# Scores without a scaled query, and router logits made transposed: a layer of gated attention and a routed feed-forward on eight cores

## The chip, the cores and the metric

The kernel runs on the 8 cores of one Trainium2 chip. Each core has its own 512 tokens (8 sequences of 64) and all of the weights; the cores exchange nothing. The time is the device time of the slowest core, in microseconds (us). All records here and below are of one profiled execution, those of core 7, its slowest core, unless another is named.

## The reference, cut to what matters

```python
# x: (64, 64, 128); attention with one head of width 8, tiled 16 times; then a routed feed-forward
x = x + tanh(g_xattn[0]) * xattn(layernorm(x), ctx, ctx, mask, Wq, bq, Wk, bk, Wv, bv, Wout, bout)
x = x + tanh(g_ffn[0]) * ffn(layernorm(x), router_w, correction_bias, up_w, down_w, shared_up_w, shared_down_w)

def xattn(query, key, value, mask, ...):
    q = query @ Wq + bq;  k = key @ Wk + bk;  v = value @ Wv + bv        # width 8
    scores = einsum('bqd,bkd->bqk', q, k) / sqrt(128)
    scores = (scores - mean) / (std(ddof=1) + 1e-8)                      # over the 64 keys
    attn = softmax(scores + where(mask, -1e-32, 0))
    return tile(attn @ v, (1, 1, 16)) @ Wout + bout

def ffn(x, ...):
    logits = x @ router_w.T                                              # 64 experts
    scores = sigmoid(logits);  sfc = scores + correction_bias
    # 8 groups of 8: keep the 4 groups with the largest sum of their top 2, then the top 8 experts
    tw = scores[top 8] / sum * 2.5
    routed = sum over e of combine[:, e] * (relu(x @ up_w[e])**2 @ down_w[e])   # I_MOE = 64
    return routed + relu(x @ shared_up_w)**2 @ shared_down_w                    # I_SHARED = 256
```

## The kernel before, in words

All five engines have orders written out by hand, with semaphores between them; no scheduler moves anything. Tokens are in four tiles of 128 (`NT`), in two halves of 256 columns (`HALF`).

**Attention.** TensorE transposes `x_s` and makes `kT_ps` and `yT_ps` (keys, and queries before the normalization); ScalarE copies both out. GpSimd turns the variance into `rstd1` by a power. TensorE spreads `rstd1` over 32 rows (`r_ps`), VectorE makes `qT` of `r_ps`, `yT` and the bias column, and eight small matmuls make the scores `su_ps`. VectorE takes their mean and variance (`bn_stats`, `bn_aggr`), GpSimd the root (`sigma`), VectorE `rz`, `shift` and the scaled scores `z_s`; ScalarE the exponentials `p_e`, VectorE the normalized `p_n`, TensorE its transposes `pT_ps`, ScalarE and VectorE a half each of the copy `pT`. `attention` multiplies with the value tiles `vw`; its first call (`x2h_ps`) adds to `cmat @ xT`, so that the sum is the residual with its mean removed.

**Split numbers.** Everything behind is done in a 32-bit format that is split in a high and a low part. `x_hi` and `x_lo` (ScalarE, VectorE, a half each time) are the parts of the residual, `up_hi` and `up_lo` those of the up weights. ScalarE makes `up_hi` piece by piece (`up_high(p)`), GpSimd makes most of `up_lo` (`up_low(p)`), VectorE one piece. `dn_hi` comes by a DMA that GpSimd issues, `dn_lo` by GpSimd's arithmetic.

**Router.** `logit_products` makes the logits as `lg_ps`, tokens on partitions: `x_hi` or `x_lo` is the stationary side, the 64 columns of `rw_hi` or `rw_lo` stream. `sums_of_squares` gives the variance `v2`, GpSimd `rstd2`; VectorE multiplies (`logit`), ScalarE takes the sigmoid (`score`), and a chain of small VectorE operations picks the groups and experts (`comb`).

**Feed-forward.** 34 units of 128 hidden rows, in 17 pairs j. `up_product(j)` is 6 matmuls of 512 columns into one of three PSUM slots; ScalarE does relu and square; VectorE multiplies with the weights (`gated`); of the pairs 4 to 15 GpSimd issues a DMA that makes the high part (`high`), VectorE the low part (`low`); `down_product(j)` accumulates. Ten up products come first (`AHEAD`), with `attention_out` behind the second, `shared_weights` behind the third and `routed_weights` behind the seventh; from there on up and down products alternate. GpSimd's order behind the router is: `rstd2`, then a wait for the first gated pair (`s_g[0]`), then three DMAs for `dn_hi`, four `up_low`, and the `dn_low` and `high` steps.

## Time and profile before

| | |
|---|---|
| median of 3 runs | 85.78 us (85.22 to 87.53) |
| the profiled execution | 86.43 us |
| its span on the slowest core (core 7) | 84.4 us; the eight spans are 82.8 to 84.4 us |
| TensorE busy | 73.9 us, 88% of the span |
| VectorE busy | 58.5 us, 69% |
| ScalarE busy | 47.4 us, 56% |
| GpSimd busy | 30.4 us, 36% |
| mean granted clock of TensorE | 0.918 to 0.919 on every core |

The span runs from the first to the last instruction of a core; 2.0 us of the profiled execution lie around it. Busy shares are means over stages with different limits: in the first 20 us no engine is busy for long and the next instruction waits for the last result, then TensorE works without a gap, and at the end VectorE does.

### The profile page before, as it was taken

What the parts mean: (1) busy time and instruction counts of PE and PEld (TensorE: products, weight loads), DVE (VectorE), ACT (ScalarE), POOL (GpSimd) and SP (SyncE); (2) the same over time, 40 slices, a digit from 0 to 9 for tenths busy, and PEclk for the clock granted to TensorE, in tenths of its full rate; (3) what the DMA queues carried; (4) which work ended last, traced back from release to release, by engine and by line L of the source; (5) the groups of instructions that cost most, each with busy time, mean ns of one, the idle gap of its engine ahead of it and who ended that gap; (6) DMA issues with size and microseconds to landing.
All of it is one profiled execution on the core that took longest, in us unless ns stands there. A gap on an engine that the chain in (4) does not pass through costs nothing.

```text
span 84.3 us, 1090 instructions; the slowest of 8 cores (82.8 to 84.4 us)
## 1 busy us (share of the span) xinstructions
PE 73.9 (88%) x332; PEld 53.6 (64%) x332; DVE 58.5 (69%) x137; ACT 47.4 (56%) x71; POOL 30.4 (36%) x46
## 2 busy tenths in 40 slices
PE   6999993069999999999999999999999977777960
PEld 2275671049999788888885665668888744446840
DVE  2162386872203698999654579999999999999360
ACT  0615354745960399899999988459669940000000
POOL 6006127926002100004996999942222222200000
PEclk9999999955555589999999999999999999999999
DMA  1869999999400000000599442659756666660003
GB/s 20 262 104 241 192 262 296 272 309 356 175 0 0 4 4 0 0 0 0 140 216 237 154 169 88 249 198 356 282 181 231 249 249 249 249 249 0 0 0 124
DMA packets 4613, 13.41 MB, mean 159 GB/s; under 512 B 768, under 2 KB 1280, under 8 KB 4608
## 3 DMA queue, kind: packets, MB, share of 16 engines
q0 software_dynamic: 2160, 7.87, 28.2%
q1 hardware_dynamic: 2016, 5.01, 21.1%
q10 hardware_dynamic: 432, 0.48, 2.4%
q14 instruction: 3, 0.02, 0.1%
q8 instruction: 2, 0.03, 0.1%
HBM read 6.80 MB, written 0.26 MB: 84 GB/s over the span
## 4 chain that ended last, share of the span: by engine, by line
DVE 36%; PE 22%; issue 20%; DMA 12%; POOL 5%; ACT 1%; DVEq 0%; POOLq 0%; ACTq 0%
DVE g_lo L620 11%; DMA dn_hi<-in_dn 8%; PE banks L728 4%; DVE own L613 4%; DVE up_raw L613 4%; DMA g_hi<-own 4%; PE banks L891 3%; PE banks L807 2%; PE banks L856 2%; PE banks L877 2%; PE banks L885 2%; POOL dn_lo L331 2%; DVE z_s L579 2%; DVE own L611 1%; PE banks L833 1%
## 5 line engine op out<-in xcount | busy, mean ns | idle before, releaser
L833 PE MATMUL banks<-x_hi,up_hi 128*128 128x512 f32 x34 | 16.5, 486 | 0.0
L613 DVE TENSOR_TENSOR own<-own,banks 128x1024 f32<-128x1024 f32 x11 | 13.3, 1214 | 4.2 <-ACT own L484 4.2
L480 ACT ACTIVATE own<-banks 128x1024 f32<-128x1024 f32 x13 | 13.0, 1034 | 3.1 <-PE banks L839 3.0
L834 PE MATMUL banks<-x_hi,up_lo 128*128 128x512 f32 x34 | 14.3, 422 | 0.0
L839 PE MATMUL banks<-x_lo,up_hi 128*128 128x512 f32 x34 | 14.3, 426 | 0.0
L484 ACT ACTIVATE own<-own 128x1024 f32<-128x1024 f32 x13 | 13.5, 1063 | 0.0
L620 DVE TENSOR_TENSOR g_lo<-own,g_hi 128x1024 fp32r<-128x1024 f32 x8 | 12.6, 1581 | 0.1
L318 POOL TENSOR_TENSOR up_lo<-up_raw,up_hi 128x512 fp32r<-128x512 f32 (+1 forms) x8 | 9.5, 1223 | 2.5 <-ACT up_hi L417 2.0
L877 PE MATMUL banks<-g_lo,dn_hi 128*128 128x512 f32 x24 | 7.9, 410 | 2.4 <-DVE g_lo L620 2.4
L873 PE MATMUL banks<-g_hi,dn_hi 128*128 128x512 f32 x24 | 9.5, 394 | 0.0
L874 PE MATMUL banks<-g_hi,dn_lo 128*128 128x512 f32 x24 | 9.4, 392 | 0.0
L834 PEld LDWEIGHTS banks<-x_hi,up_lo 128*128 128x128 f32 x34 | 7.0, 205 | 2.2 <-issue 1.0
L833 PEld LDWEIGHTS banks<-x_hi,up_hi 128*128 128x128 f32 x34 | 7.0, 205 | 2.2 <-ACT up_raw L480 0.5
L331 POOL TENSOR_TENSOR dn_lo<-dn_raw,dn_hi 128x512 fp32r<-128x512 f32 x6 | 7.6, 1292 | 0.7 <-DMA dn_hi<-in_dn 0.7
L839 PEld LDWEIGHTS banks<-x_lo,up_hi 128*128 128x128 f32 x34 | 6.8, 204 | 1.6
L865 PE MATMUL banks<-own,dn_raw 128*128 128x512 f32 x16 | 7.5, 591 | 0.0
L877 PEld LDWEIGHTS banks<-g_lo,dn_hi 128*128 128x128 f32 x24 | 4.2, 188 | 4.8 <-DVE g_lo L620 4.1
L396 POOL DMA_DIRECT2D g_hi<-own x8 | 4.4, 545 | 6.7 <-DVE own L613 6.7
L388 POOL DMA_DIRECT2D dn_hi<-in_dn x3 | 1.8, 609 | 11.3 <-DVE own L611 11.3
L873 PEld LDWEIGHTS banks<-g_hi,dn_hi 128*128 128x128 f32 x24 | 4.5, 188 | 1.1
L874 PEld LDWEIGHTS banks<-g_hi,dn_lo 128*128 128x128 f32 x24 | 4.5, 188 | 1.0
L417 ACT CAST up_hi<-up_raw 128x512 fp32r<-128x512 f32 (+1 forms) x9 | 5.1, 593 | 0.0
(149 smaller groups left out, 110.8 us busy)
## 6 DMA issues: line engine op xcount, KB each, us to landing
g_hi<-own POOLq DMA_DIRECT2D x8, 512.0 KB, 3.0
dn_raw<-in_dn SPq DMA_DIRECT2D x4, 512.0 KB, 12.4
g_hi<-up_raw POOLq DMA_DIRECT2D x4, 512.0 KB, 2.9
dn_hi<-in_dn POOLq DMA_DIRECT2D x3, 512.0 KB, 7.5
up_raw<-in_up SPq DMA_DIRECT2D x2, 512.0 KB, 7.6
up_raw<-in_up SPq DMA_DIRECT2D x1, 640.0 KB, 9.8
up_raw<-in_up SPq DMA_DIRECT2D x2, 256.0 KB, 4.0
x_s<-in_x_tok SPq DMA_DIRECT2D x1, 256.0 KB, 3.3
```

The lines of the kernel that those rows point to most:

```text
L318: eng.tensor_tensor(up_lo[:, UP_PIECES[p], :], up_raw[:, UP_PIECES[p], :], up_hi[:, UP_PIECES[p], :].bitcast(F32), ALU.subtract).then_inc( ...
L331: eng.tensor_tensor(dn_lo[:, at, :], dn_raw[:, DN_PIECES[p], :], dn_hi[:, at, :].bitcast(F32), ALU.subtract).then_inc(s_dnlo[p], 1)
L480: act.activation(act_t[j], h_ps[SLOT_OF[j]], ACT.Relu).then_inc(s_relu, 1)
L484: act.activation(act_t[j], act_t[j], ACT.Square).then_inc(s_sq, 1)
L613: dve.tensor_tensor(act_t[j], act_t[j], weight.unsqueeze(1).to_broadcast([P, PAIR, NTOK]), ALU.mult).then_inc(s_g[j], PAIR)
L620: dve.tensor_tensor(g_lo[j % NG_T][:], act_t[j], g_hi[j % NG_T][:].bitcast(F32), ALU.subtract).then_inc(s_lo, 1)
L833: pe.matmul(h, up_hi[:, i, :], x_hi[:], start=True, stop=False)
L834: pe.matmul(h, up_lo[:, i, :], x_hi[:], start=False, stop=False)
L839: ins = pe.matmul(h, up_hi[:, i, :], x_lo[:], start=False, stop=True)
L873: pe.matmul(o_ps, dn_hi[:, i - SPLIT.start, :], hi, start=False, stop=False)
L874: pe.matmul(o_ps, dn_lo[:, i - SPLIT.start, :], hi, start=False, stop=False)
L877: ins = pe.matmul(o_ps, dn_hi[:, i - SPLIT.start, :], g_lo[j % NG_T][:, k, :], start=False, stop=(i == SPLIT.stop - 1))
```

## The change: what it does, and the diff

The description speaks of the same scores and order with transposed logits; beside `before.py` the diff holds more than that. (1) The scores no longer need a scaled query: `su_ps` is the product of `kT` with the unscaled `yT`, `b_ps` (new, eight matmuls) is the bias column times `kT`, ScalarE copies it to `b_s`, and VectorE forms `z_s = su * rstd1 + b` in four operations. Mean and variance come from that, and `z_s` is scaled in place. `r_ps`, `q_m` and `qT` are gone. (2) Orders: both `cmat @ xT` products and the two weight products stand behind the scores; VectorE does the mask early, the small operations of the value path behind the variance, and the second value copy; `rw_lo` is made behind the `pT` copies; ScalarE makes `up_hi` 2 and 3 later; GpSimd's first four `up_low` wait for the normalized probabilities (`s_pn`) instead of `s_rz`, and its three `dn_hi` DMAs stand ahead of the wait for `s_g[0]`. VectorE's own `up_low` stands ahead of `v2`. (3) The logits: `rw_hi`, `rw_lo` stationary and all 512 tokens streaming, three matmuls into `lgT_ps` (64 partitions), a copy by VectorE into `lgT_s`, and four transposes into `lg_ps`. The sums of squares stand directly behind the three matmuls. PSUM banks of the attention stage are given out anew.

```diff
@@ psum @@
+        b_ps = banks[:, 0:NT, 0:SEQ]
-        su_ps = banks[:, 0:NT, 0:SEQ]
+        su_ps = banks[:, NT:2 * NT, 0:SEQ]
+        lgT_ps = banks[0:NE, 7, :]
...
@@ gpsimd @@
-            pool.wait_ge(s_rz, 1)
+            pool.wait_ge(s_pn, 2)
             for p in range(UP_LO_EARLY):
                 up_low(pool, p)
 
             pool.wait_ge(s_v2, 1)
             pool.tensor_tensor(rstd2[:], v2[:], neg_half[:], ALU.pow).then_inc(s_rstd2, 1)
-
-            pool.wait_ge(s_g[0], PAIR)
             for c, units in enumerate(DN_CHUNKS):
                 pool.dma_start(dn_hi[:, split(units), :], dn[:, units, :]).then_inc(l_dnhi[c], 16)
+
+            pool.wait_ge(s_g[0], PAIR)
...
@@ scalar @@
             act.copy(yT[:], yT_ps).then_inc(s_yT, 1)
+            act.wait_ge(s_bp, 1)
+            act.copy(b_s[:], b_ps).then_inc(s_b, 1)
...
-            values(0)
-            up_high(2)
+            act.copy(rw_hi[:], par("rwT")).then_inc(s_rwhi, 1)
...
-            values(1)
+            act.wait_ge(s_vwp, 1)
+            act.copy(vw[:, 0:2, :], vw_ps[0]).then_inc(s_vw0, 1)
...
-            up_high(3)
+            up_high(2)
...
+            up_high(3)
+            up_high(4)
             act.preload_act_table_set("sigmoid_and_others")
-            up_high(4)
             up_high(5)
...
@@ vector @@
-            dve.tensor_tensor(q_m[:], r_ps, yT[:], ALU.mult).then_inc(s_qm, 1)
-            dve.wait_ge(s_qm, 1)
-            dve.tensor_scalar(qT[:], q_m[:], b_col[:, 0:1], None, ALU.add).then_inc(s_qT, 1)
+            dve.wait_ge(s_su, 1)
+            dve.wait_ge(s_b, 1)
+            dve.wait_ge(s_rstd1, 1)
+            for t in range(NT):
+                dve.scalar_tensor_tensor(out=z_s[:, t, :], in0=su_ps[:, t, :], scalar=rstd1[:, t:t + 1],
+                                         in1=b_s[:, t, :], op0=ALU.mult, op1=ALU.add).then_inc(s_s, 1)
...
+            dve.wait_ge(s_vwp, 2)
+            dve.tensor_copy(vw[:, 2:4, :], vw_ps[1]).then_inc(s_vw1, 1)
...
+            dve.wait_ge(s_rwhi, 1)
+            dve.tensor_tensor(rw_lo[:], par("rwT"), rw_hi[:].bitcast(F32), ALU.subtract).then_inc(s_rwlo, 1)
...
+            dve.wait_ge(s_lgTp, 1)
+            dve.tensor_copy(lgT_s, lgT_ps).then_inc(s_lgT, 1)
+            up_low(dve, UP_LO_EARLY)
...
@@ tensor @@
-            def logit_products(tiles, x_part, rw_part, first, last):
-
-                for t in tiles:
-                    ins = pe.matmul(lg_ps[:, t, :], x_part[:, tile(t)], rw_part[:], start=(first and t == 0),
-                                    stop=(last and t == NT - 1))
-                return ins
+            def logits_transposed():
+
+                for k in range(2):
+                    pe.wait_ge(s_xhi, 2)
+                    pe.matmul(lgT_ps, (rw_hi, rw_lo)[k][:], x_hi[:], start=(k == 0), stop=False)
+                pe.wait_ge(s_xlo, 2)
+                pe.matmul(lgT_ps, rw_hi[:], x_lo[:], start=False, stop=True).then_inc(s_lgTp, 1)
+
+            def logit_transposes():
+
+                pe.wait_ge(s_lgT, 1)
+                for t in range(NT):
+                    ins = pe.transpose(lg_ps[:, t, :], lgT_s[:, tile(t)], ident[0:NE, 0:NE])
+                ins.then_inc(s_lg, 1)
...
             pe.wait_ge(s_rwlo, 1)
-            for i in range(2):
-                pe.wait_ge(s_xhi, i + 1)
-                logit_products(range(2 * i, 2 * i + 2), x_hi, rw_hi, i == 0, False)
-                logit_products(range(2 * i, 2 * i + 2), x_hi, rw_lo, False, False)
+            logits_transposed()
+            sums_of_squares()
             up_high_x(0)
-            pe.wait_ge(s_xlo, 2)
-            logit_products(range(NT), x_lo, rw_hi, False, True).then_inc(s_lg, 1)
+            logit_transposes()
             up_high_x(1)
-            sums_of_squares()
             for i in range(PAIR):
                 up_low_x(i)
```

Three places of the order, each before and then changed. First TensorE, from the router on; `ctxT_v` holds the squares there, and `ctxT` the copied logits.

```order
L891 MATMUL banks<-rw_hi,x_hi 128x64 x2
L891 MATMUL banks<-rw_lo,x_hi 128x64 x2
L891 MATMUL banks<-rw_hi,x_hi 128x64 x2
L891 MATMUL banks<-rw_lo,x_hi 128x64 x2
L833 MATMUL banks<-x_hi,up_hi 128x512
L834 MATMUL banks<-x_hi,up_lo 128x512
L891 MATMUL banks<-rw_hi,x_lo 128x64 x4
L833 MATMUL banks<-x_hi,up_hi 128x512
L834 MATMUL banks<-x_hi,up_lo 128x512
L885 MATMUL banks<-ones_col,ctxT_v 128x1 x4
L839 MATMUL banks<-x_lo,up_hi 128x512 x2
```

```order
L897 MATMUL banks<-x_hi,rw_hi 64x512
L897 MATMUL banks<-x_hi,rw_lo 64x512
L899 MATMUL banks<-x_lo,rw_hi 64x512
L890 MATMUL banks<-ones_col,ctxT_v 128x1 x4
L838 MATMUL banks<-x_hi,up_hi 128x512
L839 MATMUL banks<-x_hi,up_lo 128x512
L905 MATMUL banks<-ident,ctxT 128x64 x4
L838 MATMUL banks<-x_hi,up_hi 128x512
L839 MATMUL banks<-x_hi,up_lo 128x512
L844 MATMUL banks<-x_lo,up_hi 128x512 x2
```

Twelve small matmuls became three wide ones and four transposes; the sums of squares (L885, now L890) moved ahead of all up products.

Second, GpSimd between the root of the variance and the first gated pair.

```order
L377 TENSOR_TENSOR sigma<-sc_mv,pos_half 128x4 [waits s_smv]
L318 TENSOR_TENSOR up_lo<-up_raw,up_hi 128x512 [waits s_uphi0,l_up0,s_rz]
L318 TENSOR_TENSOR up_lo<-up_raw,up_hi 128x512 [waits s_uphi1,l_up1]
L318 TENSOR_TENSOR up_lo<-up_raw,up_hi 128x512 [waits s_uphi2,l_up2]
L318 TENSOR_TENSOR up_lo<-up_raw,up_hi 128x512 [waits s_uphi3,l_up2]
L384 TENSOR_TENSOR rstd2<-v2,neg_half 128x4 [waits s_v2]
L388 DMA dn_hi<-in_dn 128x1024 [waits s_g0]
L388 DMA dn_hi<-in_dn 128x1024 x2
L318 TENSOR_TENSOR up_lo<-up_raw,up_hi 128x512 [waits s_uphi5,l_up3]
```

```order
L379 TENSOR_TENSOR sigma<-sc_mv,pos_half 128x4 [waits s_smv]
L320 TENSOR_TENSOR up_lo<-up_raw,up_hi 128x512 [waits s_uphi0,l_up0,s_pn]
L320 TENSOR_TENSOR up_lo<-up_raw,up_hi 128x512 [waits s_uphi1,l_up1]
L320 TENSOR_TENSOR up_lo<-up_raw,up_hi 128x512 [waits s_uphi2,l_up2]
L320 TENSOR_TENSOR up_lo<-up_raw,up_hi 128x512 [waits s_uphi3,l_up2]
L386 TENSOR_TENSOR rstd2<-v2,neg_half 128x4 [waits s_v2]
L388 DMA dn_hi<-in_dn 128x1024 x3
L320 TENSOR_TENSOR up_lo<-up_raw,up_hi 128x512 [waits s_uphi5,l_up3,s_g0]
```

The four pieces wait for `s_pn` in the place of `s_rz`, and the DMAs no longer wait for `s_g0`.

Third, VectorE from the normalization of x to the scaled scores.

```order
L530 TENSOR_SCALAR ve<-mv 128x4 [waits s_mv1]
L534 TENSOR_TENSOR q_m<-banks,yT 128x128 [waits s_rp,s_yT]
L536 TENSOR_SCALAR qT<-q_m,b_col 128x128 [waits s_qm]
L539 TENSOR_SCALAR m_mean<-m_sum 128x1 [waits s_m]
L541 TENSOR_SCALAR m2<-m2,m_mean 128x128 [waits s_mmean]
L543 TENSOR_SCALAR bias_o<-banks,pb_s,tg 128x1 [waits s_bop]
L547 BN_STATS sc_stats<-banks 128x6 [waits s_su]
L547 BN_STATS sc_stats<-banks 128x6 x3
L549 MEMSET carrier 128x1 [waits s_sst]
L551 BN_AGGR sc_mv<-sc_stats 128x2 x4
L554 COPY bias_c<-banks 128x1 [waits s_bcp]
```

```order
L529 TENSOR_SCALAR ve<-mv 128x4 [waits s_mv1]
L532 TENSOR_SCALAR mask_t<-mask_u8 128x256 [waits l_mask]
L538 SCALAR_TENSOR_TENSOR z_s<-banks,rstd1,b_s 128x64 [waits s_rstd1,s_b,s_su]
L538 SCALAR_TENSOR_TENSOR z_s<-banks,rstd1,b_s 128x64 x3
L541 MEMSET carrier 128x1 [waits s_s]
L543 BN_STATS sc_stats<-z_s 128x6 x4
L545 MEMSET carrier 128x1 [waits s_sst]
L547 BN_AGGR sc_mv<-sc_stats 128x2 x4
L550 TENSOR_SCALAR m_mean<-m_sum 128x1 [waits s_m]
L552 TENSOR_SCALAR m2<-m2,m_mean 128x128 [waits s_mmean]
L554 TENSOR_SCALAR bias_o<-banks,pb_s,tg 128x1 [waits s_bop]
```

The scaling by `rstd1` moved from before the score matmuls to behind them, and the value path's small operations from ahead of the statistics to behind them.

## Rows read from the trace of the kernel before

**Rows 1.** Timeline of the end: start, duration, engine, line, tiles, shapes, [idle before <-releaser].

```profile
62.87 1.03 ACT L480 ACTIVATE own<-banks 128x1024 f32<-128x1024 f32 x1 [0.81 <-PE banks L839]
...
64.94 1.22 DVE L613 TENSOR_TENSOR up_raw<-up_raw,banks 128x1024 f32<-128x1024 f32 x1 [0.42 <-ACT up_raw L484]
...
76.28 2.35 DVE L620 TENSOR_TENSOR g_lo<-own,g_hi 128x1024 fp32r<-128x1024 f32 x2
```

**Rows 2.** Windows: stretch, length, busy time of each engine, granted clock, DMA share, GB/s.

```profile
14.00:17.00 3.00, 0.64 (x3) 0.21 (x2) 2.64 (x7) 2.69 (x11) 3.00 (x3) 1.00 0.94 271
...
29.00:32.00 3.00, 3.00 (x15) 2.58 (x15) 2.50 (x15) 2.93 (x5) 0.00 (x0) 0.72 0.01 3
32.00:64.00 32.00, 32.00 (x130) 23.39 (x129) 25.99 (x57) 27.00 (x31) 18.53 (x20) 1.00 0.49 156
```

**Rows 3.** The page: granted clock of TensorE in tenths, 40 slices of 2.11 us.

```profile
PEclk9999999955555589999999999999999999999999
```

**Rows 4.** Timeline of the attention stage, same columns as Rows 1.

```profile
7.41 0.27 ACT L428 COPY yT<-banks 128x128 f32<-128x128 f32 x1
...
10.00 0.52 PE L779 MATMUL banks<-kT,qT 32*64 32x64 f32 x16
...
11.00 0.61 DVE L547 BATCH_NORM_STATS2 sc_stats<-banks 128x6 f32<-128x64 f32 x4
...
12.11 1.04 POOL L377 TENSOR_TENSOR sigma<-sc_mv,pos_half 128x4 f32<-128x4 f32 x1 [3.47 <-DVE sc_mv L551]
...
13.65 3.72 POOL L318 TENSOR_TENSOR up_lo<-up_raw,up_hi 128x512 fp32r<-128x512 f32 x3 [0.50 <-DVE rz L563]
13.68 1.26 DVE L566 SCALAR_TENSOR_TENSOR shift<-sc_mv,rz 128x4 f32<-128x4 f32 x1
13.81 0.59 ACT L442 COPY vw<-banks 128x512 f32<-128x512 f32 x1 [2.25 <-PE banks L795]
...
14.86 0.85 DVE L571 SCALAR_TENSOR_TENSOR z_s<-banks,rz,mask_t 128x64 f32<-128x64 f32 x4
...
16.23 1.28 DVE L579 TENSOR_TENSOR z_s<-p_e,rden 128x128 f32<-128x128 f32 x1
...
17.62 0.29 DVE L579 TENSOR_TENSOR z_s<-p_e,rden 128x128 f32<-128x128 f32 x1
...
18.08 0.69 DVE L583 COPY pT<-banks 64x128 f32<-64x128 f32 x2 [0.17 <-PE banks L800]
...
18.52 2.05 PE L807 MATMUL banks<-pT,vw 128*128 128x128 f32 x8
...
20.61 0.47 ACT L462 ACTIVATE x_hi<-banks,bias_c 128x256 fp32r<-128x256 f32 x1 [0.32 <-PE banks L807]
```

**Rows 5.** Chain that ended last, from the router on: start, duration, what.

```profile
20.57 1.75 PE banks L891 x8
...
23.33 0.69 PE banks L891 x4
...
25.04 1.50 PE banks L885 x8
...
27.60 0.43 PE banks L833
...
30.16 1.20 PE banks L807 x8
31.36 0.24 PE banks L833
...
32.75 0.44 PE banks L901 x4
```

**Rows 6.** Timeline of the routing, and of GpSimd behind it, same columns as Rows 1.

```profile
28.35 0.42 DVE L603 TENSOR_TENSOR logit<-banks,rstd 128x256 f32<-128x256 f32 x1
...
39.27 1.29 DVE L611 TENSOR_TENSOR own<-own,banks 128x512 f32<-128x512 f32 x2 [0.42 <-PE banks L909]
...
39.15 1.81 POOL L388 DMA_DIRECT2D dn_hi<-in_dn  x3 [11.33 <-DVE own L611]
```

More of the change, by code:

```diff
@@ L200, in build @@
         logit = sb("logit", [P, NT, NE])
+        lgT_s = ctxT[0:NE, :]
         score = sb("score", [P, NT, NE])
@@ L291, in build @@
         s_x2c, s_xhi, s_xlo, s_xsq = (sem(f"s_{n}") for n in ("x2c", "xhi", "xlo", "xsq"))
-        s_ss, s_v2, s_rsq, s_rsqg, s_rstd2, s_lg, s_logit, s_score, s_route, s_comb = (sem(f"s_{n}") for n in (
-            "ss", "v2", "rsq", "rsqg", "rstd2", "lg", "logit", "score", "route", "comb"))
+        s_ss, s_v2, s_rsq, s_rsqg, s_rstd2, s_lgTp, s_lgT, s_lg, s_logit, s_score, s_route, s_comb = (sem(f"s_{n}") for n in (
+            "ss", "v2", "rsq", "rsqg", "rstd2", "lgTp", "lgT", "lg", "logit", "score", "route", "comb"))
         s_wshp, s_wsh, s_wrtp = (sem(f"s_{n}") for n in ("wshp", "wsh", "wrtp"))
@@ L570, in _ @@
             for t in range(NT):
-                dve.scalar_tensor_tensor(out=z_s[:, t, :], in0=su_ps[:, t, :], scalar=rz[:, t:t + 1],
+                dve.scalar_tensor_tensor(out=z_s[:, t, :], in0=z_s[:, t, :], scalar=rz[:, t:t + 1],
                                          in1=mask_t[:, t, :], op0=ALU.mult, op1=ALU.add).then_inc(s_z, 1)
@@ L759, in _ @@
             ins.then_inc(s_yTp, 1)
[L761 to L770 removed]
+            pe.wait_ge(s_kT, 1)
             pe.wait_ge(s_col, 1)
[L772 to L775 removed]
             for t in range(NT):
@@ L796, in _ @@
                 ins.then_inc(s_vwp, 1)
+            pe.wait_ge(s_m, 1)
+            pe.wait_ge(s_bias, 1)
             for i in range(2):
```

84 lines of the change are left out of this document (38 added, 46 removed).

## The prediction

> **What bounds the kernel now.** I read the timeline of the end first, then walked back. VectorE ends the kernel: from the multiplication that starts at 64.94 to the last low part at 78.6 its operations stand end to end, one each 1.13 us, and TensorE adds its last products behind it [rows 1]. That multiplication had waited 0.42 us for ScalarE's square, and the ReLU ahead of that square had waited 0.81 us for an up product [rows 1]. So the tail has a fixed length, and starts when TensorE has finished its last up product, at 62.8. In the windows TensorE is busy for 32.00 of the 32.00 us from 32 to 64, and for 3.00 of the 3.00 before [rows 2]. The chain says the same from 20.57 on: no piece in it is a wait [rows 5]. Two things therefore set the end: when TensorE begins this unbroken stretch, and how much work at which clock it holds. Nothing that only frees VectorE, ScalarE or GpSimd between 35 and 62 us counts.
>
> The clock: from slice 9 of the page on, about 17 us, TensorE runs at 1.2 GHz [rows 3]. It had worked 0.64 of the 3 us from 14 to 17 [rows 2], waiting for the probabilities. Full speed, 2.4 GHz, is back at 30.68: the window from 29 to 32 has a mean of 0.72, and 3 x 0.72 is 1.68 us at 0.5 and 1.32 us at 1 [rows 2]. A pass of 512 columns costs 0.43 us before and 0.24 after [rows 5], so 1 us at the low clock wastes 0.45 us. It rose inside the stretch of 512-column passes that began when the sums of squares were done, at 26.5 [rows 5].
>
> **The attention stage.** I follow the chain to the first matmul of `attention`, at 18.52 before [rows 4].
>
> Scores: `b_ps` needs only keys and bias and goes behind `yT_ps`; `su_ps` needs `yT`, which is copied at 7.68 [rows 4]. Two groups of eight at 0.52 each [rows 4] give 7.45 to 8.45, ScalarE's new copy of 256 columns (0.47, by the same form of `x_hi` [rows 4]) lies beside the second. Four new VectorE operations at 0.21 (the form of `z_s` L571, 0.85 for four) end at 9.4, statistics 0.61 and aggregation 0.45 at 10.5. Before, the statistics began at 11.00 and GpSimd's root at 12.11 [rows 4]: now 10.5, a gain of **1.6**. The new order costs some of it back: `bias_c` stands ahead of `sig_e` on VectorE and waits for TensorE, where both `cmat @ xT` products now precede it, to about 11.8: **-0.3**.
>
> Stretched operations: `shift` has 4 elements and took 1.26 us, while GpSimd's three `up_lo` ran from 13.65; the first `p_n` took 1.28 and its twin 0.29 [rows 4]. Each ended with a GpSimd piece of 1.24 us. The pieces now wait for both `p_n`, so both operations shrink: **1.0** and **1.0**. The first `p_n` is then ready at 14.1 (before 17.5). What is late next: TensorE is in the value products until 14.5, so the transposes are at 14.6 and 15.0. VectorE then has a copy that ScalarE had (0.59 [rows 4]), from 14.8 to 15.4, ahead of its `pT` copies (0.35 each): **-0.7** with the wait for the value products. `attention` starts at 15.85, a gain of 2.67, near the terms' sum of 2.6. The copy costs its whole 0.6, as nothing hides it here.
>
> `rw_lo` now has to share the time with the pieces on GpSimd (14.8 to 18.5). By the two stretched rows it waits for the end of one piece, 17.3, and is there at 17.5. The router needs it at 18.4, when the second half of `x_hi` is ready (before: 20.61 + 0.47 [rows 4], less 2.67), so nothing is lost. ScalarE's later `up_hi` 2 and 3 are there at 16.2 and 20.1; GpSimd's fourth piece ends at 21.4, and TensorE wants that one only after 30 us.
>
> **From the router on.** Before, TensorE ran from 20.57. Now it ends `attention` at 17.9 and waits for all of `x_hi` to 18.4: +0.5. Twelve products of 64 columns, 1.75 + 0.69 [rows 5], go; three passes of 512 at 0.43 come: 2.44 - 1.29, **-1.15**. That the output uses 64 partitions should save nothing; the bounds are 0.43 each and half of it, I keep 0.43. Four transposes come. No row has this shape. The nearest are four of 128 columns at full clock, 0.44 [rows 5], so 0.44 is the lower bound for the half clock; `attention`'s matmuls with their weight loads, 2.05 for eight [rows 4], bound it above by 1.0. I take twice the 0.44, **+0.9**. The copy of `lgT` (0.6) hides under the sums of squares (1.50 [rows 5]) and the first two up passes; without them TensorE would wait for it. Net +0.25. Before, the second `attention` ended at 31.36, its last 0.68 us at full clock, so at the low clock throughout it would have been 32.0; now that is 32.0 - 2.67 + 0.25 = 29.6.
>
> `v2` needs the squares at 21.2; VectorE has its `up_lo` piece ahead of it, which waits for GpSimd's fourth, so `v2` is there at 22.2, `rstd2` at 23.3, `logit` at 23.4 (before 28.35 [rows 6]). This gain of 5 is not the kernel's: `comb` is early, but the first multiplication with routed weights waits for TensorE's transposes of them, as it did for 0.42 us at 39.27 [rows 6]. It counts 0, and is cover for the added steps.
>
> The clock: the last small group, the transposes, ends at 23.1, and 512-column passes follow to 27.7; before, that stretch began at 26.5. So I expect full speed about 3.5 us earlier too, near 27.2. Up to 29.6 this makes 2.4 us into 1.3. The second `attention` ends at 28.5, where before it ended at 31.36 [rows 5]: a gain of **2.9**.
>
> **GpSimd's DMAs.** Three issues, 1.81 us [rows 6], move to 23 us, where DMA is idle (share 0.01 at 29 to 32 [rows 2]) and GpSimd waits anyway; SP's queue is not passed. GpSimd then finishes its pieces, on which the ReLUs of pairs 10 to 13 wait, some 5 us earlier. All of it hides under TensorE: 0.
>
> **Sum.** 2.9 us off TensorE's stretch, the tail unchanged: span 84.4 - 2.9 = 81.5, profiled execution 86.43 - 2.9 = 83.5. The median shown is 0.65 below the profiled one: 85.78 - 2.9 = **82.9**.
>
> **Rivals.**
>
> 1. *The clock returns when it did, at 30.7.* For: the new order breaks the dense stretch twice more (transposes, `attention`). Against: by the price above the breaks fall ahead of the stretch and behind it. 3.5 us more at the low clock cost 1.6: 84.5. The Trainium skill ("TensorE: Matmul & The Clock Gate", Part 4: PE-mode transpose) says that a transpose does not count as busy for the clock, which speaks for this rival, as the change puts four of them among the first up passes; by it the time would be this one's. The trace of before has no stretch that shows it: the transposes at 32.75 ran at full clock and it stayed up [rows 3, 5].
> 2. *The clock does not fall.* For: the idle stretch of 3 us before the transposes shrinks to short pieces. Against: TensorE still does little from 14.5 to 18.4. From 18.4 to 27.2 all passes would be fast, 8.8 x 0.45 = 4.0, but TensorE then stands at the routed weights, which are ready at 32.7 (before used at 38.8): the gain is capped near 6, time 79.8. It needs all eight cores, as the slowest counts.
> 3. *`rw_lo` waits out all of GpSimd's pieces*, not one. It is there at 18.75, and `x_lo` behind it at 19.8 in the place of 19.25, and with it the squares: 0.6 lost, 83.5. For: the pieces stand end to end. Against: `shift` got in after the first of three [rows 4].
> 4. *Slower: the low clock holds on.* If attention, the shared weights' transposes and the routed ones keep breaking the stretch, it may hold to 37. Each us beyond 27.2 costs 0.45; the gain is gone at 33.6, and 2% is lost at 37.5. To 37: 82.9 + 4.4 = 87.3. Against: up to there TensorE has up products at 1.4 us each (six passes of 0.24) between the breaks.
>
> **Numbers.** Forecast 0.66, its own range 82.0 to 83.9 (the transposes' bounds, and the clock's return a few tenths of a us to either side); rival 1 0.14; rival 2 0.08; rival 3 0.08; rival 4 0.04. The range over the cases is 80.9 to 84.8: it holds the forecast, rivals 1 and 3, and leaves out the others. 2% of 85.78 is 1.7 us, about what a measurement tells from no change, so faster means under 84.1: forecast, rival 3 and rival 2, 0.78 after a little is taken off for a gain just too small; within 2% 0.18; slower 0.04.
>
> **What would show it.** `sigma` near 10.5; `shift` near 0.2 us; the first `attention` matmul near 15.9; three `lgT` passes of 0.43 from 18.4; transposes under 1.0 in all; full clock near 27; the second `attention` ending near 28.5; no gap on TensorE from there to 61; the same tail of 1.13 us steps from 62.0. A gap on TensorE ahead of `comb`'s transposes, or of a down product, would prove the sum wrong, and so would ScalarE falling behind TensorE in the ReLUs.

## The result, and the profile after

| | before | changed |
|---|---|---|
| median | 86.19 us (4 runs, 85.22 to 87.53) | 81.46 us (4 runs, 80.49 to 85.98) |
| profiled execution | 86.43 us | 81.97 us |
| span of the slowest core | 84.4 us (core 7) | 80.1 us (cores 1 and 5) |
| spans of the eight cores | 82.8 to 84.4 us | 76.3 to 80.1 us |
| mean granted clock of the cores | 0.918 to 0.919 | 0.935 to 0.999 |

The ratio is 0.944, with an interval of 0.927 to 0.962, and the medians are 4.7 us apart. The median, 81.46, is inside the range over all cases (80.9 to 84.8), below the forecast's own (82.0 to 83.9), and 1.4 us under its number. The ratio is of 80.49 and 80.95 to 85.22 and 85.78: executions over 1.5% above the fastest of their kernel are left out of it, among them 85.98, in which one die stood at a granted clock of 0.84 to 0.87, and 81.97, the profiled one.

The first view to read is the list of cores. Before, all eight were alike; now they are not, in spans or in clocks:

```profile
core 0: 76.3 us, clock 0.975
core 1: 80.1 us, clock 0.935
core 2: 77.6 us, clock 0.997
core 3: 78.3 us, clock 0.977
...
core 7: 78.3 us, clock 0.989
```

From the page of core 1, TensorE's busy time and granted clock by slices (2.0 us each):

```profile
PE 70.6 (88%) x335; PEld 50.5 (63%) x335; DVE 57.7 (72%) x142; ACT 47.2 (59%) x71; POOL 30.3 (38%) x46
...
PEclk9999999755556999999999999999999999999999
```

[rows 3] had six slices of 5 and then an 8; here there are a 7, four slices of 5 and a 6. The next rows are windows of the changed kernel: first core 1 from 14 to 17, then core 1 and core 7 from 15.5 to 25.5 (length, busy time of PE, PEld, DVE, ACT and POOL, granted clock, DMA share, GB/s). They show that TensorE is busier in the three us that were nearly empty before, and that a core can be without the low stretch:

```profile
14.00:17.00 3.00, 2.11 (x9) 1.92 (x9) 1.51 (x5) 1.54 (x5) 2.78 (x3) 0.69 0.99 320
...
15.50:25.50 10.00, 9.34 (x32) 7.18 (x32) 5.69 (x19) 5.99 (x10) 6.47 (x7) 0.51 0.75 246
...
15.50:25.50 10.00, 9.28 (x55) 7.21 (x54) 6.76 (x27) 8.09 (x13) 6.47 (x7) 1.00 0.80 253
```

From 14 to 17 TensorE is busy for 2.11 us, before 0.64 [rows 2]. From 15.5 to 25.5 both cores are busy for nearly the same time, but with 32 matmuls at 1.2 GHz on one core and 55 at 2.4 GHz on the other.

**The attention stage,** timeline of the changed kernel, core 1 (start, duration, engine, line, tiles, shapes, [idle before <-releaser]):

```profile
8.16 0.86 DVE L538 SCALAR_TENSOR_TENSOR z_s<-banks,rstd,b_s 128x64 f32<-128x64 f32 x4 [1.14 <-POOL rstd L372]
...
10.15 1.01 POOL L379 TENSOR_TENSOR sigma<-sc_mv,pos_half 128x4 f32<-128x4 f32 x1 [1.57 <-DVE sc_mv L547]
...
11.69 0.16 DVE L564 SCALAR_TENSOR_TENSOR shift<-sc_mv,rz 128x4 f32<-128x4 f32 x1
11.81 0.87 DVE L569 SCALAR_TENSOR_TENSOR z_s<-z_s,rz,mask_t 128x64 f32<-128x64 f32 x4
...
13.19 0.29 DVE L577 TENSOR_TENSOR z_s<-p_e,rden 128x128 f32<-128x128 f32 x1
...
14.06 0.68 DVE L580 COPY vw<-banks 128x512 f32<-128x512 f32 x1
...
14.22 3.71 POOL L320 TENSOR_TENSOR up_lo<-up_raw,up_hi 128x512 fp32r<-128x512 f32 x3 [3.06 <-DVE z_s L577]
...
15.22 2.05 PE L812 MATMUL banks<-pT,vw 128*128 128x128 f32 x8 [0.69 <-DVE pT L584]
```

These answer to [rows 4]. `shift` takes 0.16 us, before 1.26; the first `p_n` (written over `z_s`) 0.29, before 1.28; GpSimd's pieces start behind both. The value copy on VectorE costs 0.68, and `attention` begins at 15.22.

**From the router on,** TensorE of core 1, at the low clock:

```profile
17.92 0.66 PE L897 MATMUL banks<-x_hi,rw_hi 128*64 128x512 f32 x1 [0.66 <-ACT x_hi L460]
...
19.23 1.70 PE L890 MATMUL banks<-ones_col,ctxT_v 128*128 128x1 f32 x8
...
21.92 0.69 PE L905 MATMUL banks<-ident,ctxT 64*128 64x64 f32 x4
...
24.84 0.63 PE L839 MATMUL banks<-x_hi,up_lo 128*128 128x512 f32 x1
...
25.26 0.46 PE L844 MATMUL banks<-x_lo,up_hi 128*128 128x512 f32 x1
...
26.26 1.05 PE L812 MATMUL banks<-pT,vw 128*128 128x128 f32 x8
```

And the same places on core 7, at 2.4 GHz throughout:

```profile
15.20 1.13 PE L812 MATMUL banks<-pT,vw 128*128 128x128 f32 x8 [0.69 <-DVE pT L584]
16.98 0.42 PE L897 MATMUL banks<-x_hi,rw_hi 128*64 128x512 f32 x1 [0.66 <-ACT x_hi L460]
...
19.55 0.46 PE L905 MATMUL banks<-ident,ctxT 64*128 64x64 f32 x4
...
22.37 1.05 PE L812 MATMUL banks<-pT,vw 128*128 128x128 f32 x8
```

On core 1 the clock rises at 25.4, during the pass that starts at 25.26: the passes before it took 0.63 us, this one 0.46, and those behind it 0.40. L812 stands there twice: first `attention` ahead of the router, which I call A1 below, then its second use in `attention_out`, A2, at 29.96 on core 7 before (the chain in [rows 5] counts it from the end of the matmul ahead, 30.16). Between them lies the whole change of the router, and the distance from A1 to A2 measures it: 11.04 us on core 1, 7.17 on core 7. Before, core 1 had 17.69 and 28.96, 11.27 apart.

Behind A2 the two kernels are the same. The tail of VectorE, core 1 of the changed kernel:

```profile
60.93 1.22 DVE L618 TENSOR_TENSOR up_raw<-up_raw,banks 128x1024 f32<-128x1024 f32 x1 [0.42 <-ACT up_raw L483]
...
72.27 2.35 DVE L625 TENSOR_TENSOR g_lo<-own,g_hi 128x1024 fp32r<-128x1024 f32 x2
```

It has the wait of 0.42 us and the durations of [rows 1], some 4.0 us earlier. From A2 to the end of the span core 1 takes 53.9 us in both kernels. So on this core the change is decided before A2. Core 7 alone differs behind it (22.37 to 78.3 is 55.9): its last addition on VectorE, at 73.17, is as early as core 0's, at 73.29, but its last output DMA landed after 3.7 us and that of core 0 after 1.7.

**Where the 4.46 us of the profiled executions went.** Slowest core before was core 7: A1 18.52, A2 29.96, end 84.4. Slowest core now is core 1: 15.22, 26.26, 80.1. A1 is 3.30 earlier, the distance 0.40 shorter, the way from A2 to the end 0.6 shorter (54.5 against 53.9: on core 7 A2 itself still ran at the low clock in part, 0.3, and the last output DMA landed 0.3 later), and 0.16 less lies around the span.

### The profile page after: what moved, and what is told of

Read it like the earlier page. It is cut to its first block, busy times and chain, and to the rows that moved or that the text cites. A ratio compares the mean times of both kernels' runs of the same rounds, so it can differ in the third digit from the quotient of the medians.

```text
span 80.1 us, 1104 instructions; the slowest of 8 cores (76.3 to 80.1 us)
## 1 busy us (share of the span) xinstructions
PE 70.6 (88%) x335; PEld 50.5 (63%) x335; DVE 57.7 (72%) x142; ACT 47.2 (59%) x71; POOL 30.3 (38%) x46
## 4 chain that ended last, share of the span: by engine, by line
PE 73%; DVE 16%; issue 3%; ACT 2%; POOL 1%; DVEq 0%; ACTq 0%; POOLq 0%
PE banks L838 11%; PE banks L839 11%; PE banks L844 10%; PE banks L870 9%; PE banks L882 6%; DVE g_lo L625 5%; PE banks L878 5%; PE banks L879 5%; PE banks L733 4%; PE banks L812 4%; DVE own L618 3%; PE banks L861 2%; PE banks L890 2%; ACT p_e L447 2%; PE banks L897 1%
## 5 line engine op out<-in xcount | busy, mean ns | idle before, releaser
L618 DVE TENSOR_TENSOR own<-own,banks 128x1024 f32<-128x1024 f32 x11 | 13.3, 1216 | 4.0 <-ACT own L483 4.0
L844 PE MATMUL banks<-x_lo,up_hi 128*128 128x512 f32 x34 | 13.8, 411 | 0.0
L483 ACT ACTIVATE own<-own 128x1024 f32<-128x1024 f32 x13 | 13.6, 1077 | 0.0
L625 DVE TENSOR_TENSOR g_lo<-own,g_hi 128x1024 fp32r<-128x1024 f32 x8 | 11.4, 1438 | 0.0
L618 DVE TENSOR_TENSOR up_raw<-up_raw,banks 128x1024 f32<-128x1024 f32 x4 | 4.9, 1220 | 1.1 <-ACT up_raw L483 1.1
L479 ACT ACTIVATE up_raw<-banks 128x1024 f32<-128x1024 f32 x4 | 4.2, 1053 | 1.9 <-PE banks L844 1.9
```

Source lines behind the costliest of these rows:

```text
L479: act.activation(act_t[j], h_ps[SLOT_OF[j]], ACT.Relu).then_inc(s_relu, 1)
L483: act.activation(act_t[j], act_t[j], ACT.Square).then_inc(s_sq, 1)
L618: dve.tensor_tensor(act_t[j], act_t[j], weight.unsqueeze(1).to_broadcast([P, PAIR, NTOK]), ALU.mult).then_inc(s_g[j], PAIR)
L625: dve.tensor_tensor(g_lo[j % NG_T][:], act_t[j], g_hi[j % NG_T][:].bitcast(F32), ALU.subtract).then_inc(s_lo, 1)
L844: ins = pe.matmul(h, up_hi[:, i, :], x_lo[:], start=False, stop=True)
```

## The experiments

Each was timed in alternation with the kernel before on its chip, and not all on one chip, so runs are best compared by their ratios. "Low stretch" in the text is time at 1.2 GHz between about 14 and 31 us, from the granted clock in the trace.

| run | what | median us | ratio to before (interval) |
|---|---|---|---|
| e1 | changed, logits as before | 83.46 | 0.969 (0.965 to 0.974) |
| e2 | before, logits as changed | 86.03 | 0.998 (0.996 to 1.001) |
| e3 | changed, GpSimd's pieces early again | 85.74 | 0.995 (0.992 to 0.999) |
| e4 | before, GpSimd's pieces late | 85.32 | 0.985 (0.973 to 0.996) |
| e5 | changed, GpSimd's DMAs late again | 81.60 | 0.943 (0.927 to 0.959) |
| e6 | changed, idle matmuls in 4 places | 80.72 | 0.938 (0.935 to 0.941) |
| e7 | before, idle matmuls | 83.92 | 0.969 (0.961 to 0.978) |
| e9 | changed, idle matmuls in 3 late places | 80.30 | 0.929 (0.920 to 0.938) |
| e10 | e9, logit passes in halves | 80.41 | 0.932 (0.926 to 0.938) |
| e11 | e1 with late idle matmuls | 80.08 | 0.925 (0.916 to 0.933) |
| e12 | e9, a bias product later | 80.99 | 0.940 (0.934 to 0.946) |
| e13 | the changed kernel once more | 82.06 | not given (before 86.07) |

### e1: the changed kernel with the logits of before

```diff
-            pe.wait_ge(s_rwlo, 1)
-            logits_transposed()
-            sums_of_squares()
-            up_high_x(0)
-            logit_transposes()
-            up_high_x(1)
+            (the 12 small products in the order of before, sums of squares behind up_high_x(1))
```

> The changed kernel with the twelve 64-column logit products of before, in their old order (sums of squares behind the first up products again, no copy, no transposes). Theory A, the gain is the attention stage and the clock: the logits are worth next to nothing, 2.44 us of products against 1.29 of passes, 0.7 of transposes and 0.5 of waiting, so the time stays within 0.5 us of the changed kernel, 81.0 to 82.0. Theory B, the transposed logits themselves shorten TensorE's stretch, by 64-column products that waste the array and hold the clock down: at least 1.5 us of the gain goes, 83 or more, and the low clock lasts longer than in the changed kernel.

Measured: 83.46 us, 2.0 more than the changed kernel (81.46) and 2.7 less than before. So the logits, which the prediction priced at +0.25 us, are worth some 2 us, and only in this company. (The changed kernel's own executions fall into two groups, see e13: e1 is 1.4 us above the upper group and 2.3 to 3.0 above the lower.) The views that explain it are TensorE's timeline on core 4 (clock low):

```profile
15.28 2.04 PE L810 MATMUL banks<-pT,vw 128*128 128x128 f32 x8 [0.69 <-DVE pT L584]
17.17 0.60 PE L894 MATMUL banks<-rw_hi,x_hi 128*128 128x64 f32 x2
...
26.70 1.91 PE L810 MATMUL banks<-pT,vw 128*128 128x128 f32 x8
```

and on core 1 (clock full):

```profile
15.29 1.13 PE L810 MATMUL banks<-pT,vw 128*128 128x128 f32 x8 [0.98 <-DVE pT L584]
16.69 0.38 PE L894 MATMUL banks<-rw_hi,x_hi 128*128 128x64 f32 x2 [0.27 <-ACT x_hi L460]
...
21.79 1.05 PE L810 MATMUL banks<-pT,vw 128*128 128x128 f32 x8
```

At full clock A1 to A2 is 6.50 us, 0.67 shorter than with transposed logits (7.17). But these 0.67 us don't reach the end. Behind A2 the weights of the routed experts (`vw`) are transposed, on core 1 of e1 and then on core 0 of the changed kernel:

```profile
30.55 0.83 PE L912 MATMUL banks<-ident,vw 128*128 128x128 f32 x4 [0.27 <-DVE vw L702]
...
30.82 0.60 PE L922 MATMUL banks<-ident,vw 128*128 128x128 f32 x4
```

With the old logits TensorE waits there for VectorE's routing, and the next up product starts at 31.15, in the changed kernel at 31.18. Both cores had A1 at 15.3 and end at 76.3. So at full clock the two orders of the logits are worth the same to the kernel.

At the low clock A1 to A2 is 11.42 on core 4, where the low stretch is 13.65 us and reaches beyond A2, to 28.9. All four executions of e1 had a core with a mean clock of 0.895 to 0.916 and a span of 81.5 to 81.7 us. In the eleven executions of the changed kernel that e13 counts no mean clock is under 0.935.

### e2: the kernel before with the new logits alone

```diff
-            (12 small products between x_hi, x_lo and the up products)
+            logits_transposed()
+            sums_of_squares()
+            up_high_x(0)
+            logit_transposes()
+            up_high_x(1)
```

> The kernel before with the transposed logits alone: three passes, the copy, four transposes, sums of squares directly behind the passes; attention stage and GpSimd's order as before. Theory A: 85.5 to 86.2, no change, as TensorE still stands idle for 3 us before the transposes of the probabilities and falls to the low clock. Theory B: 84.5 or less, with full clock back some 3 us earlier, because the stretch of 512-column passes begins earlier.

Measured: 86.03 us, ratio 0.998. No effect that can be told from none. On the cores whose record is complete the clock is low for 10.2 us (17.5 to 27.8, core 0) or 13.65 us (14.8 to 28.5, core 2), and A1 to A2 is 11.1 to 11.8 us. By themselves they gain nothing. (Core 3 has a mean clock of 1.000 in the list of this run, yet its passes took 0.63 us until 30: it has no record of the clock until its first rise. The durations of passes are the safer reading.)

### e3 and e4: GpSimd's pieces

e3 is the changed kernel with the old wait, e4 the kernel before with the new one:

```diff
 e3 (gpsimd)
-            pool.wait_ge(s_pn, 2)
+            pool.wait_ge(s_rz, 1)
 e4 (gpsimd)
-            pool.wait_ge(s_rz, 1)
+            pool.wait_ge(s_pn, 2)
```

> The changed kernel with GpSimd's four low-part pieces released by rz again, ahead of the softmax. Theory A (contention): shift is back at 1.2 us and the first normalization at 1.3, the attention matmuls start 1.5 to 2 us later, and TensorE's idle time grows, so that the clock falls on more cores and for longer: 83.5 to 85. Rival: the value products and the copy on VectorE now set the start of attention, so the stretch hides beside them: under 82.2.

> The kernel before with one line changed: GpSimd's four low-part pieces wait for both normalized probabilities in the place of rz. Theory A (contention was on the chain of the softmax): shift 1.26 us and the first normalization 1.28 us fall to 0.2 and 0.3, the attention matmuls start 1.8 to 2.1 us earlier, and the time falls by 1.5 to 2.5 us: 83.7 to 84.7, with the clock falling as before or for a shorter time. Rival: ScalarE's value copies and up_hi pieces take the place of the stretch, or the pieces come too late for TensorE: within 0.7 us of before.

e3 measured 85.74 us, ratio 0.995: this one line takes nearly the whole gain away, more than was expected (83.5 to 85). Its timeline, core 6:

```profile
12.27 2.49 POOL L320 TENSOR_TENSOR up_lo<-up_raw,up_hi 128x512 fp32r<-128x512 f32 x2 [0.76 <-DVE rz L561]
12.30 1.25 DVE L564 SCALAR_TENSOR_TENSOR shift<-sc_mv,rz 128x4 f32<-128x4 f32 x1
13.47 1.95 DVE L569 SCALAR_TENSOR_TENSOR z_s<-z_s,rz,mask_t 128x64 f32<-128x64 f32 x4
14.93 0.35 ACT L447 ACTIVATE p_e<-z_s,shift 128x64 f32<-128x64 f32 x1 [3.88 <-DVE z_s L569]
...
17.96 0.55 PE L812 MATMUL banks<-pT,vw 128*128 128x128 f32 x1 [0.55 <-DVE pT L584]
```

`shift` waits out the first piece, and `z_s` takes 1.95 us in the place of 0.87. Before the change the same operation took 0.85 beside the same pieces [rows 4], because one of its inputs came from PSUM (`banks`); since the change both `z_s` and `mask_t` lie in SBUF. The Trainium skill ("SBUF — State Buffer", section "SBUF: two separate sides") says that a VectorE operation with two SBUF inputs and a GpSimd operation that reads SBUF exclude each other for a whole instruction, whichever comes first. These traces agree: 1.25 against 0.16 for four elements per partition, 1.95 against 0.87 for the four `z_s`, and 0.85 where one input is in PSUM. From `shift` to A1 it is 5.66 us here and 3.53 in the changed kernel; the contention would cost it 2.1. A1 stands at 17.0 to 18.0 on the eight cores, and the clock was low for 6.8 to 13.7 us on each.

e4 measured 85.32, ratio 0.985. Its timeline, core 0:

```profile
13.68 0.16 DVE L566 SCALAR_TENSOR_TENSOR shift<-sc_mv,rz 128x4 f32<-128x4 f32 x1
...
14.28 0.62 ACT L417 CAST up_hi<-up_raw 128x512 fp32r<-128x512 f32 x1
14.80 0.35 ACT L450 ACTIVATE p_e<-z_s,shift 128x64 f32<-128x64 f32 x1
...
15.80 0.29 DVE L579 TENSOR_TENSOR z_s<-p_e,rden 128x128 f32<-128x128 f32 x1
...
17.23 2.04 PE L807 MATMUL banks<-pT,vw 128*128 128x128 f32 x8
```

From `shift` to A1 it was 4.84 us before; here it is 3.55 on core 0 and 2.93 on core 4. So the two stretched operations are worth 1.9 where nothing steps in (the prediction had 2.0). On core 0 it is 1.3, as ScalarE is busy with `up_hi` when it should begin `p_e`; over the eight cores it is 1.1 to 1.9. The low clock is as long as before on six cores (13.65 us), and the time falls by 1.3 us by the ratio (1.7 by the medians), less than the 1.5 to 2.5 expected and about what A1 gains.

### e5: GpSimd's DMAs behind the first gated pair again

```diff
+            pool.wait_ge(s_g[0], PAIR)
             for c, units in enumerate(DN_CHUNKS):
                 pool.dma_start(dn_hi[:, split(units), :], dn[:, units, :]).then_inc(l_dnhi[c], 16)
-            pool.wait_ge(s_g[0], PAIR)
```

> The changed kernel with GpSimd's three dn_hi DMAs behind the wait for the first gated pair again. Forecast of the sum: no effect, within 0.5 us of the changed kernel, 81.0 to 82.0, as TensorE sets the pace to 60 us. Rival: the low parts of the down weights come later, VectorE's first g_lo is stretched and delayed, and TensorE waits at the first split down product: 82.5 or more.

Measured: 81.60, ratio 0.943 against 0.944. The DMAs' new place is worth nothing that the time shows: e5's four executions fall into the changed kernel's two groups (e13). It isn't quite nothing on a core at full clock. On the six cores whose A2 is at 22.3 to 23.9 the way from A2 to the end is 54.3 us, in the changed kernel 53.8 to 54.0 (core 7 aside); on core 3 TensorE waits 0.19 us at 35.6 for one of GpSimd's `up_lo`. On core 0, the slowest of e5, it is 53.9.

### e6, e7 and e9: matmuls that compute nothing, to keep TensorE busy

`fill(n, bank)` issues n matmuls of a constant, 512 bf16 columns, into a bank that nobody reads; the results of the kernel are untouched.

```diff
 e6 (changed kernel)
+            fill(2, 6)                      # ahead of the bias product
             pe.wait_ge(s_bo, 1)
 ...
                 pe.transpose(pT_ps[i], ...)
+                fill((1, 3)[i], 6)
 ...
+            fill(3, 6)
             pe.wait_ge(s_rwlo, 1)
             logits_transposed()
 e9: as e6, without fill(2, 6)
 e7 (kernel before)
+            pe.wait_ge(s_z, NT)
+            fill(7, 3)                      # ahead of the probabilities' transposes
 ...
                 pe.transpose(pT_ps[i], ...)
+                fill((0, 2)[i], 3)
```

> The changed kernel with nine idle matmuls of constants (as in the warm-up) into an unused PSUM bank, placed where TensorE waits: two ahead of the bias product, one and three behind the two transposes of the probabilities, three ahead of the logits. Theory A (what is left is the clock): mean granted clock 0.97 or more on every core with no long low stretch in the router, and 79.0 to 80.5. Rival (the clock costs little, or the fill stands in the way): 81 to 82.5, with attention or the logits starting 0.3 to 1 us later.

> The kernel before with idle matmuls of constants where TensorE waits for the probabilities (seven behind the last scaled score, two behind the second transpose), attention stage and logits as before. Theory A (the low clock from 17 to 30.7 us is most of what is to be had): the clock stays up on most cores, the stretch of 12 us at half speed becomes 6 to 7, and the time falls by 3 to 5 us on cores that were at full clock, 81.5 to 83.5. Rival (64-column products and single-column sums bring the clock down anyway): it falls a few us later, and the time is 84.5 to 86.5.

> The changed kernel with the idle matmuls only behind the two transposes (one and three) and ahead of the logits (three), none ahead of the bias product, where two of them stood on the chain to sigma's successor at the low clock. Theory A: 79.5 to 80.5, faster than with the early ones (80.7), slowest core at most 78. Rival: the early ones were what kept the clock up: cores fall again, 81 to 82.

e7: 83.92 us, a ratio of 0.969, which is 2.7 us less than before (3.1 by the medians, 83.92 and 87.00). It lies between the two expectations (81.5 to 83.5, and 84.5 to 86.5). The attention stage gained nothing in it: A1 is at 17.4 to 19.8 on the eight cores (before 17.6 to 18.5), late above all where the fills themselves ran at the low clock. But the clock is low for 3.4 us on every core in the place of 13.65, and A1 to A2 is 6.5 to 6.7 us in the place of 11.3 to 11.4. Some of this is lost again: A2 to the end is 55.0 to 55.2 us in the place of 53.9 to 54.5, and on core 0 TensorE waits 0.36 us for the routed weights, as in e1. So a shorter low stretch alone is worth 2.7 us in time, with no gain from the attention stage. This is the run that shows the clock as a cost of its own, apart from all that the change did. Its fills, A1 and A2, core 0:

```profile
14.45 3.17 PE L729 MATMUL banks<-const-bfloat16-1.0 128*32 128x512 bf16 x7 [2.39 <-DVE z_s L571]
...
18.45 1.16 PE L815 MATMUL banks<-pT,vw 128*128 128x128 f32 x8
...
24.97 1.05 PE L815 MATMUL banks<-pT,vw 128*128 128x128 f32 x8
```

e6: 80.72, just above the 79.0 to 80.5 expected, and all cores at 0.996 or more. Its early fill cost something: on the cores that still ran at the low clock at 10 us, the bias product came at 12.3 to 12.4 in the place of 11.3, and their A1 at 16.8 to 17.2 in the place of 15.8 to 16.5.

e9 has no early fill: 80.30 us, 1.2 less than the changed kernel's median, 1.8 less than when that ran again (e13). The intervals of the two ratios overlap (0.920 to 0.938, and 0.927 to 0.962). TensorE's timeline in e9, core 7:

```profile
15.64 0.39 PE L734 MATMUL banks<-const-bfloat16-1.0 128*32 128x512 bf16 x1
...
16.23 0.82 PE L734 MATMUL banks<-const-bfloat16-1.0 128*32 128x512 bf16 x3
16.98 1.16 PE L818 MATMUL banks<-pT,vw 128*128 128x128 f32 x8
18.07 0.82 PE L734 MATMUL banks<-const-bfloat16-1.0 128*32 128x512 bf16 x3
```

The fills lie in the waits for `pT` and for `x_hi`. On six cores `attention` begins when it would have anyway (15.1 to 15.9). On cores 3 and 7, at 1.2 GHz to the end of the value products and the slowest of this run, the first fill holds up the second transpose, and A1 is 16.9 and 17.0, on such cores of the changed kernel 16.5. No core has a low stretch between 15 and 31 us.

What the fills take away is the changed kernel's upper group: in six of its eleven executions a core has a mean clock of 0.935 or 0.936 (e13), and in none of the 22 executions of e6 and e9 to e12 is one under 0.956. Against its lower group (80.45 to 81.13) e9's four executions (80.05 to 80.77) gain little.

### e10, e11 and e12: looking for a better version

```diff
 e10 (on e9)
-                for k in range(2): one pass over x_hi[:] for rw_hi, one for rw_lo
+                for i in range(2): pe.wait_ge(s_xhi, i + 1); two passes over x_hi[:, HALF[i]]
-            fill(3, 6)
+            fill(1, 6)
 e11 (on e1): fill((1, 3)[i], 6) behind the transposes, fill(2, 6) ahead of the router
 e12 (on e9): the second cmat @ xT product moved behind the second transpose, one fill fewer there
```

> The kernel with late idle matmuls, and the two passes over x_hi cut into halves of 256 columns, so that the first half starts when the first half of x_hi is there (one idle matmul ahead of it in the place of three). Theory A: TensorE's wait of 0.66 us for x_hi is partly filled, the sums of squares start 0.3 to 0.5 us earlier if x_lo allows: 79.6 to 80.2. Rival: the last pass waits for x_lo and the squares for ScalarE anyway, so nothing moves: 80.0 to 80.7, as without the cut.

> The changed kernel with the logit products of before and the late idle matmuls (one and three behind the transposes, two ahead of the router). Theory C (the transposed logits cost 0.6 us at full clock, by the two first-to-second attention distances of 6.50 and 7.17 us, and pay only by holding the clock up): with the clock held by idle matmuls this is the faster one, 79.4 to 80.0, unless 64-column products bring the clock down on some cores, which the rows will show as a low stretch after 17 us. Theory B (they are shorter at any clock): 80.8 or more with no low stretch.

> The kernel with late idle matmuls, and the second product of cmat and xT moved from ahead of the bias product to behind the second transpose, where TensorE waits (in the place of one idle matmul). Theory A: on cores that run the first 13 us at the low clock the attention matmuls start at 15.6 to 16.0 and not at 16.5 to 17.0, so the slowest core falls from 78.0 to about 77.2: 79.3 to 79.9. Rival: the second transpose and the copies set it anyway: 80.0 to 80.6.

e10: 80.41, no better than e9 (80.30, intervals overlap). In its traced execution the clock was low on cores 3 and 5, from 21.0 to 24.4 and from 20.6 to 24.0, as on no core of e9's. The smaller fill may be why; one trace of each doesn't show it. No gain is left of the halves.

e11: 80.08. No core has a low stretch in the router, and A1 to A2 is 6.73 to 6.76 us, e9's 7.19 to 7.21. So with the clock held by the fills, the old logits bring A2 0.45 us nearer; e1 had 0.67 without fills, and what is missing is e11's fill ahead of the router, which starts its products 0.2 us late. As in e1 nothing of it reaches the end: from A1 to the end e11's cores take 61.0 to 61.3 us, and e9's 61.0 to 61.2. The times don't separate the two either: 0.925 (0.916 to 0.933) and 0.929 (0.920 to 0.938).

e12: 80.99, above both expectations, though its interval still overlaps e9's (0.934 to 0.946, and 0.920 to 0.938). On the cores that are still at the low clock in the value stage A1 is at 17.2 to 17.4; the moved product stands ahead of `attention` there and no longer in a wait.

e9 and e11 both beat the kernel before, and by their medians the changed one; e11 shows that the transposed logits are not needed for it.

### e13: the changed kernel once more

> The changed kernel again, beside the three others on one chip: 80.5 to 82, the slowest core set by how long its clock is low. Both theories of the clock expect the cores to differ by the start of their low stretch: none with a low stretch in the router above 78.5 us of span but those that stay low for 10 us, at 80.

Measured: 82.06 (80.45 to 82.11), before 86.07. Together with the first measurement, its 85.98 left out, and e5, which times as the changed kernel, there are eleven executions, and they fall into two groups. In six of them one or two cores have a mean clock of 0.935 or 0.936. In the two of these that are traced that is a low stretch of 10.2 us from about 15.2 to 25.4. The largest span is then 80.1 to 80.3 and the time 81.97 to 82.11. In the other five no core is under 0.96, the largest span is 78.5 to 79.3, and the time 80.45 to 81.13. The spread of the changed kernel is this coin: whether one of eight cores has the long low stretch. The median of its first four executions, 81.46, lies between the groups, where no single one does.

## Why the prediction was right, and where it was not

A1 and A2 by core, in us:

```
core            0      1      2      3      4      5      6      7
before   A1   18.50  17.69  18.29  18.49  17.62  17.64  18.47  18.52
         A2   29.93  28.96  29.73  29.93  29.00  29.06  29.91  29.96
changed  A1   15.31  15.22  16.53  15.83  16.53  15.23  15.30  15.20
         A2   22.49  26.26  23.71  24.46  23.70  26.28  22.47  22.37
low, us        3.4*  10.2     0     3.4     0    10.2    3.4*    0
```

(The low stretches with a star lie before 15 us. Cores 2 and 4 were at 1.2 GHz from the start to 15.7 and 15.9.)

**Where the end is set: right for the slowest core, not for a core at full clock.** On core 1 A2 to the end is the same as before, TensorE is without a gap from A2 to the tail, and the early routing bought nothing: VectorE's first multiplication with routed weights waited 1.51 us for TensorE's transposes, before 0.42 [rows 6]:

```profile
35.24 1.28 DVE L616 TENSOR_TENSOR own<-own,banks 128x512 f32<-128x512 f32 x2 [1.51 <-PE banks L922]
```

But the sum's "It counts 0, and is cover for the added steps" holds only while TensorE is late. At full clock TensorE with the old logits waits for the routed weights (0.27 us in e1, 0.36 in e7), and the early routing is worth the 0.67 us that the new logits cost ahead of A2.

**Scores, +1.6, and the bias order, -0.3: right on a like core.** On core 1 `shift` moved from 12.86 to 11.69, 1.17 us, the sum said 1.3. `sigma` came at 10.15 (predicted near 10.5).

**Stretched operations, 2.0, and the value copy, -0.7: right.** From `shift` to A1 core 1 took 4.83 us before and takes 3.53 now: 1.30, as summed. e4 gives the first part by itself as 1.1 to 1.9, and e3 gives what the contention would cost the changed kernel as 2.1.

So on core 1, A1 is 2.47 earlier, where the prediction had 2.67. The prediction started from core 7, whose clock rose only at 13.6, so that its eight value products took 2.89 us and core 1's 1.97. Its like in the changed kernel is core 3 (clock up at 13.3, value products 2.81 us), with A1 at 15.83 where the prediction had 15.85. Cores 2 and 4, at 1.2 GHz to 15.7 and 15.9, gain less: their value products take 3.8 us and end at 15.3, in the sum at 14.5, and A1 is at 16.53.

**`rw_lo`: neither here nor there.** It waited out the rest of a piece on four cores (0.8 to 1.2 us in all, 1.16 on core 0) and not on the other four (0.26 on core 1). A1 to A2 is the same with the wait and without it (7.18 on core 0, 7.17 on core 7), so rival 3 cost nothing.

**Router, +0.25: sizes near, use not seen.** The three passes took 0.42 to 0.46 each on core 1, from start to start, and the wait for all of `x_hi` 0.66 (predicted 0.5). The transposes took 0.69 us at the low clock and 0.46 at the full one; the prediction took 0.9 between bounds of 0.44 and 1.0. On a core at full clock the new router is 0.67 slower than the old up to A2 (e1). That the dense passes would help the clock was not in the sum.

**The clock: the term that was mis-sized.** The step reads "So I expect full speed about 3.5 us earlier too, near 27.2", and the sum took it for every core. For a core whose clock falls it holds: on core 1 full speed came back at 25.4 in the place of 28.7, 3.3 earlier, on core 5 at 25.4 in the place of 29.0, and A1 to A2 became 0.23 shorter on core 1, as the sum had it. But only these two cores fell for long. Core 3 fell at 20.1 for 3.4 us, and the five others not at all behind A1; there A1 to A2 is 7.2 us in the place of 11.4 (core 0 and core 7: 4.3 gained). That is rival 2's mechanism, to which I gave 0.08 because "it needs all eight cores, as the slowest counts". It did not need all eight. The latest starters, with A1 at 18.5 before and 16.5 now, are without a low stretch later and end at 77.6; the slowest is a core that starts early and falls, 80.1. And in five of eleven executions no core falls for long, and the time is 80.5 to 81.1 (e13).

So the number's place in the range is in part luck. Six executions, at 82.0 to 82.1, go as forecast, 0.8 to 0.9 us under its number; the other five go by rival 2's mechanism at a smaller gain than its 79.8, and two of them, 80.45 and 80.49, lie below the range.

The 1.5 us between 83.5, forecast for the profiled execution, and 81.97 are made up like this: 0.63 because the slowest core is a warm one with A1 at 15.22 and not 15.85, 0.6 of the way from A2 to the end (above), 0.16 around the span, and the rest, 0.17, of the distance, which is 0.40 shorter when core 1 now is set against core 7 before.

**The DMAs, 0: right** (e5).

**Rival 1**, the clock back at 30.7, fell, and with it the time of 84.5. The Trainium skill ("TensorE: Matmul & The Clock Gate", Part 4: PE-mode transpose) says that a transpose does not count as busy for the clock in the way a matmul does. The four transposes are short here, 0.46 us between dense passes on core 7, and the clock stayed up through them; no run isolates them, so the rule is neither borne out nor refuted.

**What holds together, and how far it is shown.** Neither piece of the change brings the gain: the logits alone 0.2% (e2), the pieces alone 1.5% (e4), all but the logits 3.1% (e1), all but the pieces 0.5% (e3), all of it 5.6%. No run has the new scores alone, or all but the scores; their part rests on core 1's `shift`, 1.17 us earlier. What all have in common is TensorE's idle time between about 13 and 18 us. Matmuls that do nothing but fill this time shorten the low stretch and with it take 2.7 us off the kernel before (e7), and with them none of 22 executions of the changed one, or of e1, takes over 81.5 us (e6, e9 to e12). That is shown. That the transposed logits help by being dense passes in place of small ones fits e1, e2 and e11 (with fills their help is gone), but no run put denser passes of another kind there, so it is argued, not shown. Open is also why one core falls and its neighbour with the same timeline doesn't: cores 1 and 7 had the same work up to A1, at 15.22 and 15.20, and A2 3.9 us apart.

## What to carry to other kernels

A wait on TensorE ahead of a long dense stretch, as here between 13 and 18 us, can cost its own length and then the low clock of the work behind it: price both, by the passes' durations at either clock, and look at the granted clock core by core, since the slowest core counts and may be another one after the change. A gain at one place counts only if nothing behind it takes it back: measure to the end of the span too, as the 0.67 us of e1 show. Ahead of moving work to GpSimd, list VectorE's operations beside it that have both inputs in SBUF, however small; a change that gives an operation a second SBUF input makes it one of them. And where a stage must wait, a few matmuls into an idle bank are worth a try, placed in the wait and not ahead of something that is due.
